# A Trainium2 decoder layer: high pieces of q and k stored once and loaded twice, x2 kept in rows until the end

## The chip, the cores and the metric

One core of one Trainium2 chip runs the whole program. The metric is the device time of one execution in microseconds. The kernel before takes 249.03 us, the median of three runs (247.94 to 249.05).

## The reference

A decoder layer for 4 batches of 512 rows of 256 values, with 16 heads of 16 values, float32:

```
qh, kh, vh = heads of x @ Wq, x @ Wk, x @ Wv              # [4, 16, 512, 16]
dist   = max(|qh|^2 - 2 qh.kh + |kh|^2, 0)
scores = exp(-gamma[h] * dist / sqrt(16)), kept strictly above the diagonal
x  = layernorm(x + concat_heads(scores @ vh) @ Wo)
x  = layernorm(x + tril(ctx @ ctx^T) @ x)
xq, wq = x, weight scaled by 448 / max|.| over the whole tensor, rounded to fp8 and back
x  = layernorm(x + xq @ wq^T + bias)
```

x after the second layernorm is called x2 here. Its maximum is taken over all four batches, so no value of x2 can be quantised before the last batch is through its second layernorm.

## The kernel before

The program works in periods. In period n TensorE computes the scores of batch n, finishes batch n-1 (Wo, both layernorms, the context product), and projects q and k of batch n+1. A head stage does the projections of batch 0 and 1, and period 0; a last period without scores closes batch 3, and the tail quantises x2 and does the feed-forward part. The order of the work is written out by hand for each engine (the functions `period` of TensorE, ScalarE, VectorE and GpSimd), and each engine runs its list in order, waiting on semaphores. SyncE (SP) issues all large DMAs from one queue, in the order of its own program; what stands behind a wait there waits too.

**Distances.** To keep float32 accuracy, q and k are split in two pieces, high (ScalarE, line 780 and near) and the rest (VectorE, line 989). One matmul must multiply high with high, high with rest and rest with high, so each head's operand is a stack of three blocks of 16 rows and 4 rows for the norms: k_stack holds high, high, rest and q_stack high, rest, high. A stack of 52 rows stands at partition 0 and another at partition 64 (z = 0 and 1). The pieces have their channels on the partitions, so they go through memory to be reordered: `top_out` (L280) and `rest_out` (L286) store a piece of 128 rows in piece_dram, which has three blocks per half of k or q, and `load` (L292, its DMAs at L305) reads 48 rows times the heads for each z. `top_out` writes the high piece into two of the three blocks, from a source that is broadcast. u counts the four pieces of a batch: 0 is k and 1 is q of the first half of the heads, 2 and 3 of the second half. `norms_out` (L308, L314) stores the norms, `norms_back` (L317, L324) loads two rows for each stack and z.

```
sp.dma_start(stack[HALF * z:HALF * z + NORM, c * QUAD + heads.start:c * QUAD + heads.stop, :].bitcast(F32),
             src[z][:, heads, :]).then_inc(landed or stack_ld[c], 16)
```

The head stage's order on SP (L352 to L363) is: stores of the first half, loads of k's first head and then its other heads, q's first head, norms of the first half, q's other heads, the context rows c_in (L361), Wo (L362), stores of the second half, its norms out, its loads, its norms back; then `stacks(1)` for batch 1, which for the first half waits only for TensorE's use of the stacks. In every later period `stacks` (L333) does the same, with x of the batch after (`rows_in`, L327) and the context rows (L331) at its end.

**A period's end.** The last work of period n on TensorE is: the last `attend` (L541), transposes of the context (L476), transposes of x2 of batch n-1 (`x2_transposed`, L600) into both banks of m_ps, and the context gram matrix (`context_gram`, L491) out of cT into the same banks, so it waits until both are evicted. VectorE's list there is: clamp 14 (L1006), the four writes of x2 (`ln_out`, L1054), its half of the context's eviction (L1012), clamp 15, its half of x2's eviction (L1059), the maximum (L1064). ScalarE evicts the other halves (L850 for x2). After the gram the next period begins with its first distances (`product`, L498), which wait for the stacks and the norms.

```
x2_transposed(n - 1, 0, scores)
x2_transposed(n - 1, 1, scores)
if scores:
    context_gram(n, 0)
    context_gram(n, 1)
```

**The tail.** After the maximum is spread (TensorE L731 and L733), TensorE adds residual and bias into all eight banks (L742). ScalarE scales the transposed x2 of each batch to bfloat16 (`near`, L945), VectorE's `quantise` makes the rounding constant of it in two bfloat16 steps (L1127, L1128) and adds it to the scaled x2 (L1130), and a subtraction takes it away again: for batches 0 and 2 on GpSimd (L1375), for 1 and 3 on VectorE (L1244). TensorE multiplies with the weight (L751), VectorE takes row statistics (L1248) and shifts (L1261), GpSimd the reciprocal roots (L1383), ScalarE closes the rows (L956), SP stores them (L379).

## Time and profile before

| | |
|---|---|
| median of three runs | 249.03 us (247.94 to 249.05) |
| the profiled execution | 249.83 us |
| its span, first to last instruction | 248.1 us |
| TensorE matmul busy | 206.2 us, 83% |
| TensorE weight loads busy | 136.7 us, 55% |
| VectorE busy | 160.1 us, 65% |
| ScalarE busy | 138.3 us, 56% |
| GpSimd busy | 108.6 us, 44% |
| SP's queue, share of 16 DMA engines | 53.0% |

The shares are means over stages with different limits: a head that ends at 66.5 us, three periods that end at 114.1, 160.2 and 198.9 us, and the last period with the tail, to 248.1 us. In the rows below, PE is TensorE's matmul, PEld its weight load, DVE VectorE, ACT ScalarE, POOL GpSimd; a letter q behind an engine's name is its sequencer (SPq issues the DMAs). L12 is line 12 of the kernel.

### The profile page before, as it was taken

How to read it: one execution, taken by the hardware profiler on the slowest of the kernel's cores; microseconds unless marked ns; L12 is line 12 of the kernel's file. 1: busy time of each engine (PE TensorE's matmuls, PEld its weight loads, DVE VectorE, ACT ScalarE, POOL GpSimd, SP SyncE). 2: the span in 40 equal slices, each digit the busy share in tenths (PEclk: the TensorE clock that was granted, in tenths of full speed). 3: DMA queues.
4: the chain of work that ended last, by engine and by line, in shares of the span. 5: the costliest groups of instructions: out<-in, count | busy, mean ns of one | idle time of the engine just before them, and what ended most of it. 6: DMA issues, size and time to landing. Idle time of an engine off the chain costs nothing.

```text
span 248.1 us, 4081 instructions
## 1 busy us (share of the span) xinstructions
PE 206.2 (83%) x1429; PEld 136.7 (55%) x1429; DVE 160.1 (65%) x263; ACT 138.3 (56%) x225; POOL 108.6 (44%) x186
## 2 busy tenths in 40 slices
PE   7894984899299999979999998999989888799150
PEld 7672742455268567546867574577555557654020
DVE  6845474189025976791597967337978517779992
ACT  3664785586157597616686774477864210061335
POOL 8101345145432447525433672273788152323632
PEclk9999799599889999999999999999999999999855
DMA  5987999898596058959903697692000000000207
GB/s 170 258 262 164 277 286 217 250 168 281 118 170 161 3 210 202 278 160 181 192 9 126 189 196 273 141 176 45 4 0 0 3 1 3 0 0 0 85 5 248
DMA packets 17602, 34.20 MB, mean 138 GB/s; under 512 B 1776, under 2 KB 9328, under 8 KB 16240
## 3 DMA queue, kind: packets, MB, share of 16 engines
q1 hardware_dynamic: 17008, 33.37, 53.0%
q10 hardware_dynamic: 576, 0.59, 0.7%
q8 instruction: 11, 0.18, 0.3%
q14 instruction: 7, 0.06, 0.1%
HBM read 18.75 MB, written 15.20 MB: 137 GB/s over the span
## 4 chain that ended last, share of the span: by engine, by line
PE 56%; DVE 15%; DMA 9%; issue 6%; ACT 6%; POOL 4%; SPq 2%; ACTq 1%; DVEq 0%; POOLq 0%
PE o_ps L541 12%; PE m_ps L491 7%; PE s_ps L498 7%; PE m_ps L555 6%; PE m_ps L456 4%; PE m_ps L590 4%; PE m_ps L410 4%; DMA q_stack<-norm_dram 3%; DMA piece_dram<-piece 3%; DVE x L1054 3%; DVE e_sb L1130 2%; POOL e_sb L1295 2%; DVE e_sb L1128 2%; ACT x2b L956 2%; DMA norm_dram<-n_piece 2%
## 5 line engine op out<-in xcount | busy, mean ns | idle before, releaser
L1006 DVE TENSOR_SCALAR e_sb<-e_sb,clamp_hi,clamp_lo 128x1280 f32<-128x1280 f32 x64 | 60.3, 976 | 52.9 <-ACT e_sb L817 52.9
L1295 POOL TENSOR_SCALAR_AFFINE_SELECT e_sb<-e_sb 128x384 f32<-128x384 f32 x64 | 47.1, 736 | 78.1 <-DVE e_sb L1006 78.0
L809 ACT ACTIVATE e_sb<-s_ps 128x1024 f32<-128x1024 f32 x32 | 33.1, 1034 | 24.8 <-PE s_ps L498 24.5
L541 PE MATMUL o_ps<-e_sb,v_sb 128*32 128x128 f32 (+3 forms) x512 | 39.3, 444 | 2.9 <-POOL e_sb L1298 2.9
L498 PE MATMUL s_ps<-q_stack,k_stack 52*128 52x512 f32 (+2 forms) x192 | 29.2, 368 | 12.2 <-DMA q_stack<-norm_dram 7.6
L498 PEld LDWEIGHTS s_ps<-q_stack,k_stack 52*128 52x128 f32 x192 | 20.4, 196 | 25.5 <-issue 15.4
L817 ACT ACTIVATE e_sb<-s_ps 128x1024 f32<-128x1024 f32 x32 | 33.6, 1050 | 0.0
L541 PEld LDWEIGHTS o_ps<-e_sb,v_sb 128*32 128x32 f32 x512 | 14.8, 111 | 24.7 <-issue 17.2
L1298 POOL TENSOR_SCALAR_AFFINE_SELECT e_sb<-e_sb 128x128 f32<-128x128 f32 x64 | 22.0, 344 | 0.0
L498 PE MATMUL z_ps<-q_stack,k_stack 52*128 52x256 f32 x64 | 21.6, 337 | 0.0
L813 ACT ACTIVATE e_sb<-z_ps 128x512 f32<-128x512 f32 x32 | 19.5, 610 | 0.0
L491 PE MATMUL m_ps<-cT 128*128 128x512 f32 (+3 forms) x64 | 18.5, 440 | 0.9 <-ACT x2T L850 0.9
L1313 POOL TENSOR_TENSOR rstd<-var_eps,neg_half 128x2 f32<-128x2 f32 x16 | 12.6, 792 | 12.0 <-DVE var_eps L1033 12.0
L555 PE MATMUL m_ps<-wo_sb,oT 128*128 128x256 f32 x64 | 15.3, 385 | 0.8 <-ACT oT L823 0.8
L850 ACT ACTIVATE x2T<-m_ps 128x512 f32 (+1 forms) x4 | 2.4, 598 | 23.9 <-PE m_ps L600 23.9
L590 PE MATMUL m_ps<-x,gram 128*128 128x256 f32 x60 | 14.7, 386 | 0.0
L491 PEld LDWEIGHTS m_ps<-cT 128*128 128x128 f32 x64 | 10.5, 190 | 7.5 <-issue 4.9
L555 PEld LDWEIGHTS m_ps<-wo_sb,oT 128*128 128x128 f32 x64 | 11.6, 190 | 2.7 <-issue 1.0
L498 PEld LDWEIGHTS z_ps<-q_stack,k_stack 52*128 52x128 f32 x64 | 12.6, 197 | 0.8
L1054 DVE TENSOR_SCALAR x<-y,stats,rstd 128x256 f32<-128x256 f32 x32 | 12.3, 438 | 0.5 <-POOL rstd L1313 0.3
L835 ACT ACTIVATE gram<-m_ps 128x512 f32<-128x512 f32 (+1 forms) x12 | 6.3, 526 | 10.9 <-PE m_ps L491 10.9
L1019 DVE TENSOR_TENSOR y<-m_ps,x2b 128x512 f32<-128x512 f32 x8 | 5.5, 692 | 10.3 <-PE m_ps L555 10.2
(176 smaller groups left out, 379.6 us busy)
## 6 DMA issues: line engine op xcount, KB each, us to landing
piece_dram<-piece SPq DMA_DIRECT2D x16, 512.0 KB, 7.0
k_stack<-piece_dram SPq DMA_DIRECT2D x14, 384.0 KB, 5.7
q_stack<-piece_dram SPq DMA_DIRECT2D x14, 384.0 KB, 7.9
piece_dram<-piece SPq DMA_DIRECT2D x16, 256.0 KB, 6.9
x2b<-in_x SPq DMA_DIRECT2D x4, 512.0 KB, 8.4
c_in<-in_ctx SPq DMA_DIRECT2D x4, 512.0 KB, 11.7
out_x<-x2b SPq DMA_DIRECT2D x8, 256.0 KB, 2.2
k_stack<-piece_dram SPq DMA_DIRECT2D x2, 288.0 KB, 5.8
```

The costliest lines, as they stand in the source:

```text
L491: last = mm(m_ps[i % 2][:, at:at + w], cT[:, k, j * P:(j + 1) * P], cT[:, k, j * P:S], start=(k == 0), stop=(k == C - 1))
L498: return mm(dst, k_stack[rows, n, j * P:(j + 1) * P], q_stack[rows, n, 0:w], start=True, stop=True)
L541: last = mm(o_ps[32 * q:32 * q + 32, 0:w], v_sb[:, j, head(n), :], e_sb[:, slot, KEY_AT[j]:KEY_AT[j] + w], start=(g % 2 == 0 and j == 3), ...
L555: last = mm(m_ps[p][:, (t % 2) * E:(t % 2 + 1) * E], oT[:, c, t * P:(t + 1) * P], wo_sb[:, c, :], start=(c == 0), stop=(c == C - 1))
L590: last = mm(m_ps[0][:, (t % 2) * E:(t % 2 + 1) * E], gram[:, at:at + P], x1[:, j, :], start=(j == 0), stop=(j == t))
L809: act_fn(e_sb[:, slot:slot + 2, 0:S], s_ps[0][:].rearrange("p (h s) -> p h s", h=2), ACT.Exp).then_inc(exp_done, 1)
L813: act_fn(e_sb[:, slot:slot + 2, 2 * S:PACK], z_ps[:].rearrange("p (h s) -> p h s", h=2), ACT.Exp).then_inc(exp_done, 1)
L817: act_fn(e_sb[:, slot:slot + 2, S:2 * S], s_ps[1][:].rearrange("p (h s) -> p h s", h=2), ACT.Exp).then_inc(exp_done, 1)
L1006: nc.vector.tensor_scalar(e, e, clamp_hi[:, head(h):head(h) + 1], clamp_lo[:, head(h):head(h) + 1], ALU.min, ALU.max).then_inc(clamped, 1)
L1054: nc.vector.tensor_scalar(dst[:, t, :], y[:, t, :], mean, rstd[:, t:t + 1], ALU.subtract, ALU.mult).then_inc(normed, 1)
L1295: g.affine_select(out=blocks, in_=blocks, compare_op=ALU.is_gt, fill=0.0, base=0, pattern=[[0, 3], [-1, P]], channel_multiplier=1)
L1298: g.affine_select(out=block0, in_=block0, compare_op=ALU.is_gt, fill=0.0, base=0, pattern=[[-1, P]], channel_multiplier=1).then_inc(masked, 1)
```

## The change

It has two parts. The first concerns the pieces: piece_dram has two blocks per half instead of three, `top_out` stores the high piece once, and `load` issues four DMAs where it issued two. For q and each z one DMA reads both blocks (high, rest) into 32 rows, a second reads the high block again into 16 rows. For k one DMA reads the high block into 32 rows, from a source that is broadcast over a leading dimension of two, and a second reads the rest into 16 rows. The waits for the stacks count twice as far. In the head stage both first heads and the first half's norms are loaded before the other heads, and c_in and Wo behind the second half's norms.

The second part concerns x2: it gets its own rows for every batch, and x2T, its transposes in the periods, their evictions and the gram's waits for them go. VectorE evicts the context and does clamp 15 before it writes x2. In the tail TensorE transposes x2 of batches 0 to 2 before the maximum, batch 3 later, into banks from which `near` (now two operations per batch) and the rounding read directly. Rounding is split into `magics`, `totals` and `differences`; the subtraction of batches 0, 1 and 3 is done by VectorE, that of batch 2 by GpSimd once all four rounding constants are there. The residual matmuls are spread between the products.

```diff
@@ constants and tensors
 BLOCKS = 3
-TOP_AT = (slice(0, 2), slice(0, 3, 2))
-REST_AT = (slice(2, 3), slice(1, 2))
...
-        piece_dram = nc.dram_tensor("piece_dram", [B * 2 * C, BLOCKS, P, S], F32).ap()
+        piece_dram = nc.dram_tensor("piece_dram", [B * 2 * C, 2, P, S], F32).ap()
...
-        x2 = sb("x2", [P, T, E])
+        x2 = sb("x2", [P, B * T, E])
...
-        x2T = sb("x2T", [P, C, B * S])
...
+        x2T_at = [banks[0:2], banks[2:4], banks[6:8], banks[2:4]]
+        closed = [banks[n] for n in (4, 5, 0, 1, 6, 7, 2, 3)]
@@ SyncE
             def top_out(pb, u):
...
-                sp.dma_start(piece_dram[cell_of(pb, u)].rearrange("a i p s -> p (a i) s")[:, TOP_AT[u % 2], :],
-                             piece[:, u, 0:1, :].bitcast(F32).to_broadcast([P, 2, S])).then_inc(piece_st[u], 16)
+                sp.dma_start(piece_dram[cell_of(pb, u)].rearrange("a i p s -> p (a i) s")[:, 0:1, :],
+                             piece[:, u, 0:1, :].bitcast(F32)).then_inc(piece_st[u], 16)
...
-                src = piece_dram[cell_of(pb, u)].rearrange("a i (d z h) s -> z (a i d) h s", z=2, h=QUAD)
+                src = piece_dram[cell_of(pb, u)].rearrange("a i (d z h) s -> z (a i) d h s", z=2, h=QUAD)
+                at = slice(c * QUAD + heads.start, c * QUAD + heads.stop)
+                many = heads.stop - heads.start
                 for z in range(2):
-                    sp.dma_start(stack[HALF * z:HALF * z + NORM, c * QUAD + heads.start:c * QUAD + heads.stop, :].bitcast(F32),
-                                 src[z][:, heads, :]).then_inc(landed or stack_ld[c], 16)
+                    row = HALF * z
+                    if u % 2:
+                        sp.dma_start(stack[row:row + 2 * D, at, :].bitcast(F32),
+                                     src[z][:, :, heads, :]).then_inc(landed or stack_ld[c], 16)
+                        sp.dma_start(stack[row + 2 * D:row + 3 * D, at, :].bitcast(F32),
+                                     src[z][0, :, heads, :]).then_inc(landed or stack_ld[c], 16)
+                    else:
+                        sp.dma_start(stack[row:row + 2 * D, at, :].bitcast(F32),
+                                     src[z][0:1, :, heads, :].to_broadcast([2, D, many, S])).then_inc(landed or stack_ld[c], 16)
+                        sp.dma_start(stack[row + 2 * D:row + 3 * D, at, :].bitcast(F32),
+                                     src[z][1, :, heads, :]).then_inc(landed or stack_ld[c], 16)
...
             load(0, 0, True, slice(0, 1), stack_first)
-            load(0, 0, True, slice(1, QUAD))
             load(0, 1, True, slice(0, 1), stack_first)
             norms_back(0, 0, 32)
+            load(0, 0, True, slice(1, QUAD))
             load(0, 1, True, slice(1, QUAD))
-            sp.dma_start(c_in[:], ctx_rows[:, 0:T, :]).then_inc(c_in_ld, 16)
-            sp.dma_start(wo_sb[:], Wo.rearrange("(c p) n -> p c n", p=P)).then_inc(wo_in, 16)
...
             norms_back(0, 1)
+            sp.dma_start(c_in[:], ctx_rows[:, 0:T, :]).then_inc(c_in_ld, 16)
+            sp.dma_start(wo_sb[:], Wo.rearrange("(c p) n -> p c n", p=P)).then_inc(wo_in, 16)
@@ TensorE, periods
-                if i < 2 and n:
-                    pe.wait_ge((x2T_act, x2T_dve)[i], past(n))
...
-                else:
-                    idled(22)
-                x2_transposed(n - 1, 0, scores)
-                x2_transposed(n - 1, 1, scores)
-                if scores:
                     context_gram(n, 0)
...
@@ TensorE, end
-            idled(4)
+            x2_transposed(0)
+            x2_transposed(1)
+            pe.wait_ge(added, past(4 * B))
+            x2_transposed(2)
+            idled(6, z_ps)
...
             pe.wait_ge(ident_scaled, 1)
-            for n in range(B * T // 2):
...
+            residual(0)
+            pe.wait_ge(quant_parts, 1)
+            residual(1)
             pe.wait_ge(quant, 1)
...
+            quantised(0)
+            pe.wait_ge(quant_parts, 2)
+            x2_transposed(3)
+            quantised(1)
+            pe.wait_ge(quant_parts, 3)
+            residual(2)
+            quantised(2)
+            pe.wait_ge(quant_parts, 4)
+            pe.wait_ge(biased, past(B))
+            residual(3)
+            quantised(3)
@@ ScalarE
-            def x2_transposed(b):
-                act.wait_ge(x2T_mm, 2 * b + 1)
-                act_fn(x2T[:, 0, bass.ds(S * b, S)], m_ps[0][:], ACT.Copy).then_inc(x2T_act, 1)
...
             def near(b):
-                act_fn(x2_near[:, b], x2T[:, :, b * S:(b + 1) * S], ACT.Copy, scale=fin[:, 2:3]).then_inc(scaled, 1)
+                act.wait_ge(x2T_mm, b + 1)
+                for c in range(C):
+                    last = act_fn(x2_near[:, b, c], x2T_at[b][c], ACT.Copy, scale=fin[:, 2:3])
+                last.then_inc(scaled, 1)
@@ VectorE
-            def x2_transposed(b):
-                dve.wait_ge(x2T_mm, 2 * b + 2)
-                nc.vector.tensor_copy(x2T[:, 1, bass.ds(S * b, S)], m_ps[1][:]).then_inc(x2T_dve, 1)
...
                 if scores:
                     clamp(n, 14)
+                    ctx_transposed(n)
+                    clamp(n, 15)
                 ln_out(n - 1, 1, 0)
...
                 ln_out(n - 1, 1, 1)
                 if scores:
-                    ctx_transposed(n)
-                    clamp(n, 15)
-                    x2_transposed(n - 1)
                     largest(n - 1)
...
-            quantised(0)
-            quantised(1)
+            for b in range(2):
+                magics(b)
+                totals(b)
+                differences(b)
             rows_seen(0)
             rows_seen(1)
+            magics(2)
+            totals(2)
             shifted(0)
-            quantised(2)
+            magics(3)
+            totals(3)
             shifted(1)
-            quantised(3)
+            differences(3)
             rows_seen(2)
@@ GpSimd
-            quantised(0)
             for n in range(B * T // 2):
                 rows = slice(2 * n, 2 * n + 2)
                 if n == 2:
-                    quantised(2)
+                    pool.wait_ge(quant_parts, 3)
+                    pool.wait_ge(magic_set, 4)
+                    g.tensor_tensor(x2q[:, 2], total[:, 2], magic[:, 2], ALU.subtract).then_inc(x2_pool, 1)
```

## Rows read from the trace of the kernel before

**Rows 1.** The page: the span, TensorE's clock and the DMA share in 40 slices

```profile
span 248.1 us, 4081 instructions
...
PEclk9999799599889999999999999999999999999855
DMA  5987999898596058959903697692000000000207
```

**Rows 2.** The chain of waits, 8 to 70 us (start us, us, what)

```profile
16.32 4.95 DMA norm_dram<-n_piece
...
26.29 7.73 DMA piece_dram<-piece
...
35.77 8.59 DMA q_stack<-norm_dram
...
62.05 4.48 issue
```

**Rows 3.** The chain of waits, end of period 1, 100 to 128 us

```profile
106.35 1.59 DVE x L1054 x4
...
108.07 0.64 PE m_ps L600 x4
...
108.83 0.61 ACT x2T L850
...
109.57 4.55 PE m_ps L491 x16
114.13 0.79 PE s_ps L498 x5
```

**Rows 4.** Windows: A:B length, each engine's busy us, PEclk, DMA share, GB/s

```profile
64.36:64.60 0.24, 0.00 (x0) 0.00 (x0) 0.00 (x0) 0.00 (x0) 0.24 (x2) 1.00 0.11 43
35.00:42.00 7.00, 4.94 (x46) 2.77 (x46) 3.95 (x5) 4.75 (x8) 2.74 (x6) 1.00 0.99 176
58.00:60.00 2.00, 2.00 (x14) 1.33 (x16) 2.00 (x3) 1.73 (x4) 1.15 (x2) 1.00 1.06 404
```

**Rows 5.** Timeline of SP's issues, 60 to 114 us (start, us, what, count)

```profile
62.90 0.54 SPq L324 DMA_DIRECT2D k_stack<-norm_dram  x2
...
93.51 0.82 SPq L305 DMA_DIRECT2D k_stack<-piece_dram  x2
...
109.35 0.92 SPq L305 DMA_DIRECT2D k_stack<-piece_dram  x2
...
112.50 0.40 SPq L327 DMA_DIRECT2D x2b<-in_x  x1
```

**Rows 6.** SP's waits: us in total, times, longest us

```profile
SPq L283 <- ACT piece L780: 42.3, 4, 20.0
```

**Rows 7.** Timeline of VectorE, 103 to 110 us

```profile
105.48 0.95 DVE L1006 TENSOR_SCALAR e_sb<-e_sb,clamp_hi,clamp_lo 128x1280 f32<-128x1280 f32 x1 [0.71 <-ACT e_sb L817]
...
107.85 0.68 DVE L1012 COPY cT<-m_ps 128x512 f32<-128x512 f32 x1
```

**Rows 8.** The page's DMA issues: count, KB each, us from issue to landing

```profile
x2b<-in_x SPq DMA_DIRECT2D x4, 512.0 KB, 8.4
```

**Rows 9.** The chain of waits, beginning of period 2: x's first transposes

```profile
127.25 0.63 PE m_ps L395 x4
```

**Rows 10.** Timeline of the tail, 219 to 234 us

```profile
219.66 4.27 ACT L945 ACTIVATE e_sb<-x2T,fin 128x1024 bf16<-128x1024 f32 x4 [1.85 <-DVE fin L1233]
...
221.30 0.43 DVE L1128 TENSOR_SCALAR e_sb<-e_sb 128x1024 bf16<-128x1024 bf16 x1
...
223.26 2.24 POOL L1375 TENSOR_TENSOR e_sb<-e_sb 128x1024 bf16<-128x1024 f32 x1 [4.36 <-DVE e_sb L1130]
...
223.55 2.23 DVE L1128 TENSOR_SCALAR e_sb<-e_sb 128x1024 bf16<-128x1024 bf16 x1
...
227.27 1.22 DVE L1244 TENSOR_TENSOR e_sb<-e_sb 128x1024 bf16<-128x1024 f32 x1
...
233.03 2.23 DVE L1128 TENSOR_SCALAR e_sb<-e_sb 128x1024 bf16<-128x1024 bf16 x1
```

More of the change, by code:

```diff
@@ L593, in attend_context, with x2_transposed, idled @@
                     last.then_inc(xat_mm, 1)
-            def x2_transposed(b, c, scores):
-                if scores:
-                    pe.wait_ge((cT_act, cT_dve)[c], b + 2)
+            def x2_transposed(b):
                 pe.wait_ge(normed, 8 * b + 8)
-                for t in range(T):
-                    last = tr(m_ps[c][:, t * P:(t + 1) * P], x2[:, t, c * P:(c + 1) * P], ident[:])
+                for c in range(C):
+                    for t in range(T):
+                        last = tr(x2T_at[b][c][:, t * P:(t + 1) * P], x2[:, T * b + t, c * P:(c + 1) * P], ident[:])
                 last.then_inc(x2T_mm, 1)
-            def idled(times):
+            def idled(times, bank=s_ps[1]):
                 for _ in range(times):
-                    tr(s_ps[1][:, 0:P], ident[:], ident[:])
+                    tr(bank[:, 0:P], ident[:], ident[:])
             def period(n, scores, prep):
@@ L733, in _, with residual, quantised @@
             mm(banks[4][:, 0:1], ones_row, top, start=True, stop=True).then_inc(amax_spread, 1)
-            idled(8)
-            pe.wait_ge(ident_scaled, 1)
-            for n in range(B * T // 2):
-                if n == 2 * (B - 1):
-                    pe.wait_ge(biased, past(B))
-                    pe.wait_ge(x2T_act, past(B))
-                    pe.wait_ge(x2T_dve, past(B))
-                mm(banks[n][:, :], ident_s, x2b[:, 2 * n:2 * n + 2, :], start=True, stop=False)
-            pe.wait_ge(quant, 1)
-            for n in range(B * T // 2):
-                b = n // 2
-                if n % 2 == 0:
-                    pe.wait_ge((x2_even, x2_odd)[b % 2], b // 2 + 1)
-                for t in range(2):
-                    at = (2 * n + t) % T * P
-                    for c in range(C):
-                        last = mm(banks[n][:, t * E:(t + 1) * E], x2q[:, b, c, at:at + P], wqT[:, c, :],
-                                  start=False, stop=(t == 1 and c == C - 1))
-                last.then_inc(ffn_mm, 1)
+            def residual(b):
+                for n in (2 * b, 2 * b + 1):
+                    mm(closed[n], ident_s, x2b[:, 2 * n:2 * n + 2, :], start=True, stop=False)
+            def quantised(b):
+                pe.wait_ge(*((x2_pool, 1) if b == 2 else (x2_quant, (1, 2, 0, 3)[b])))
+                for n in (2 * b, 2 * b + 1):
+                    for t in range(2):
+                        at = (2 * n + t) % T * P
+                        for c in range(C):
+                            last = mm(closed[n][:, t * E:(t + 1) * E], x2q[:, b, c, at:at + P], wqT[:, c, :],
+                                      start=False, stop=(t == 1 and c == C - 1))
+                    last.then_inc(ffn_mm, 1)
+            pe.wait_ge(ident_scaled, 1)
+            residual(0)
+            pe.wait_ge(quant_parts, 1)
+            residual(1)
+            pe.wait_ge(quant, 1)
+            quantised(0)
[9 more added lines that the diff above has]
+            quantised(3)
         @block.scalar
@@ L944, in near, with closing @@
             def near(b):
-                act_fn(x2_near[:, b], x2T[:, :, b * S:(b + 1) * S], ACT.Copy, scale=fin[:, 2:3]).then_inc(scaled, 1)
+                act.wait_ge(x2T_mm, b + 1)
+                for c in range(C):
+                    last = act_fn(x2_near[:, b, c], x2T_at[b][c], ACT.Copy, scale=fin[:, 2:3])
+                last.then_inc(scaled, 1)
+            def closing(n):
+                act.wait_ge(shift_ready, n + 1)
+                for t in range(2):
+                    at = 2 * n + t
+                    act_fn(x2b[:, at, :], closed[n][:, t * E:(t + 1) * E], ACT.Identity, bias=shift[:, at:at + 1],
+                           scale=row_rstd[:, at:at + 1]).then_inc(normed, 1)
             near(0)
@@ L949, in _ @@
             near(2)
-            act.wait_ge(x2T_dve, past(B))
             near(3)
-            for n in range(B * T // 2):
-                act.wait_ge(shift_ready, n + 1)
-                for t in range(2):
-                    at = 2 * n + t
-                    act_fn(x2b[:, at, :], banks[n][:, t * E:(t + 1) * E], ACT.Identity, bias=shift[:, at:at + 1],
-                           scale=row_rstd[:, at:at + 1]).then_inc(normed, 1)
+            closing(0)
+            for n in range(1, B * T // 2):
+                closing(n)
         @block.vector
@@ L1171, in quantise_weight @@
                 dve.wait_ge(scale_dve, 1)
-                near, tmp = (x2T[:, 0, h * S // 2:(h + 1) * S // 2].bitcast(BF16).rearrange("p (c e) -> p c e", c=C) for h in range(2))
+                near, tmp = (y[:, h, :].bitcast(BF16).rearrange("p (c e) -> p c e", c=C) for h in range(2))
                 link(nc.vector.tensor_scalar(near, wT, fin[:, 3:4], None, ALU.mult))
-                t = x2T[:, 1, 0:S].rearrange("p (c e) -> p c e", c=C)
-                link(quantise(wT, fin[:, 3:4], near, tmp, t))
+                t = y[:, 2:4, :]
+                link(magic_of(near, tmp))
+                link(rounded([wT[:, c] for c in range(C)], fin[:, 3:4], tmp, t))
                 nc.vector.tensor_tensor(wqT[:], t, tmp, ALU.subtract).then_inc(quant, 1)
```

64 lines of the change are left out of this document (28 added, 36 removed).

## The prediction

> **What bounds the kernel now.** I read the page first: how long the span is, and where the DMA engines' share and TensorE's clock stand in each slice [rows 1]. The DMA line is at 7 to 9 for most of the first 62 us and near 0 from about 174 us on; the clock falls in slices 5, 8, 11 and 12 and in the last three. So there are three stages with different limits. Up to 66.5 us TensorE waits for memory: in the chain of waits stand the first norm store, a piece store, norm loads of 8.59 us, and 4.48 us of TensorE idling up to 66.53 [rows 2]. TensorE also stands still before 44.4, where the 8.59 us end. In the three periods after it the chain is TensorE, and at each period's end it leaves TensorE for VectorE, which writes x2, for the transposes of x2 and for their eviction [rows 3]. From 199 us on DMA is idle and VectorE sets the pace.
>
> The windows give the price of a byte [rows 4]. With loads of 48 rows alone in flight, all sixteen engines are busy (0.99) and move 176 GB/s. Stores run at 404 GB/s. Norm loads, alone in their window, keep a share of 0.11, which is 1.8 engines, busy at 43 GB/s, so 24 GB/s for an engine that works alone and 49 for two. A norm load has two rows, in SBUF and in memory: it goes to two engines. The 48-row load is spread over all.
>
> **The change, part by part.** I cost it against the profiled execution: 248.1 us of span, 249.83 with what lies around it, 0.8 above the median of the runs, 249.03.
>
> *The stores.* Each of 16 high-piece stores shrinks by 256 KB, 0.65 us at 404 GB/s. In the periods they lie beside TensorE's work. In the head eight of them are in the queue before batch 1's first norms: -5.2 us.
>
> *The loads.* A pair (k and q of one half, both z) was four loads of 384 KB, at 176 GB/s 8.9 us. It becomes eight: the q rows (32), the k rows that are read twice (32 in SBUF, in memory a leading dimension of two with step 0, then 16), and four of 16 rows. q's two blocks of 16 rows follow one another with one step, as three did before, so I count them as 32 rows on all engines. The twice-read k rows are the question. No load of this trace has 32 on one side and 2 on the other. One bound is sixteen engines (nearest row: the 48-row load), the other is two (the norm load, whose memory side also leads with two). I take two: the parts must be equal on both sides, 2 is the largest number that divides both 2 and 32, and two rows do go to two engines here [rows 4]. The Trainium skill, DMA: Bandwidth & Descriptors, section Rules for kernel authors, speaks against the change in the same way: an outermost dimension of c below 16, a leading zero-stride broadcast above all, confines the DMA to at most c engines. By that rule the sum is the one below; by the 48-row load alone it would be the first rival's.
>
> On two engines one such load, 256 KB or 262,144 bytes, takes 262,144 / 49 GB/s = 5.4 us, two of them 10.7. These engines carry their sixteenth of the pair's other 1 MB too: 64 KB, 2.7 us at 24 GB/s, 6.0 at the crowded 11 (176/16). A pair is thus complete after 13.4 to 16.7 us against 8.9: +4.5 to +7.8, middle +6.1. Everything that is queued behind goes through the same two engines (stores, norms, x), since each takes its sixteenth.
>
> *Head.* Before TensorE can start batch 1, three pairs pass: batch 0's first half (first heads and rest), its second half, batch 1's first half. TensorE waited there already, so the delay is all path: 3 x 6.1 = +18.4, less the stores' 5.2. The context (512 KB) and Wo loads are moved behind the second half's norms; the context transposes come straight after the distances that these norms release, so 0 to 2 us, I take 1. Wo is used only before batch 1: nothing while that waits for its norms. Norm loads before the rest of the heads let the first distances start earlier, by at most the 4.95 us of the norm store [rows 2], but the second distances wait for the rest, which is now later: nothing. Sum +14.2 (+8.3 to +20.2).
>
> *SP's queue.* 36 more loads at 0.41 us (0.82 for two) [rows 5] are 15 us. In the periods SP waits 42.3 us for the first piece alone [rows 6], which covers them; in the head it waits for landings that are now later. Behind SP's waits stand the stores and norm stores, counted below. Without that cover each 1 us of issuing would be 1 us on the norms.
>
> *Periods 1 and 2, end.* The wait for x2's transposes and two evictions go; the gram needs only the context's eviction, which VectorE now does ahead of a clamp and four x2 writes. That eviction ended 108.53 [rows 7], now behind the clamp before it at about 107.1, so the gram can start at 107.2 instead of 109.57: -2.4 us [rows 3]. What is late next are the norms. The first-half pair is issued at 93.51 [rows 5]; with 13.4 to 16.7, and four stores of 0.65 behind it, the norm stores get through at 109.5 to 112.8 and land about 1 later; norm loads need 3.6 us from their issue to the distances (62.90 to 66.53, [rows 2, 5]). That makes 114.1 to 117.4, where before 114.13 stands: the 2.4 are lost, and up to 3.3 more.
> *Their beginning.* The second half's pair and x come at 109.35 and 112.50; x lands 8.4 after its issue [rows 5, 8], at 120.9, and is wanted at 127.25 [rows 9]: slack 6.3. The loads are now issued 2.5 us ahead of the period (3.6 less four issues of 0.27) instead of 4.8, so 4.0 is left against +4.5 to +7.8: +0.5 to +3.8. A period: +0.5 to +7.1, middle +4; two: +8.
> *Period 3* loads nothing for a next batch: -2.4 in full.
>
> *Tail.* The transposes of batches 0 to 2 (four take 0.64, [rows 3], so 24 some 4 us) replace idle matmuls while VectorE finishes batch 3: nothing; if they ran over, the maximum behind them would be late by as much. Batch 3's stand where TensorE waits for the differences. ScalarE's first scaling is two evictions of 0.61 instead of 4.27/4 [rows 3, 10]: +0.15. VectorE's bf16 step took 0.43, but 2.23 when GpSimd's subtraction ran beside it, twice [rows 10]: the first subtraction goes to VectorE (+1.22) and the second waits until the last bf16 step is done: -3.6. Sum -2.2. The new waits hold up residual matmuls on TensorE and the later pairs' rstds on GpSimd; row statistics and shifts wait for those, and VectorE is busy with batch 3's rounding then: nothing. Trace: the collision hits the bf16 step; the subtraction of 1.22 never ran beside GpSimd's. The Trainium skill, SBUF — State Buffer, section SBUF: two separate sides, says a VectorE operation with two SBUF inputs and a GpSimd operation that reads SBUF exclude each other for the whole instruction. By that rule VectorE's last subtraction waits some 0.7 us, and the tail gives -1.5. I take -2.
>
> **Sum:** +14.2 + 8 - 2.4 - 2 = +17.8, so 267.6 on the profiled 249.83, and **267 us** as a median. Ends: +8.3 + 1.0 - 2.4 - 2.2 = +4.7 (254) and +20.2 + 14.2 - 2.4 - 1.3 = +30.7 (280).
>
> **Rivals.**
> 1. *All sixteen engines carry the twice-read rows*: the change does what it says. The loads stay at 8.9 us a pair, so head -5.2 + 1, three periods -2.4 each, tail -2: 236 us, faster. For it: the SBUF side has 32 rows. Against it: the norm loads. It decides as soon as those loads run on eight engines or more (1.3 us instead of 5.4).
> 2. *Two engines, but hidden*: the pair runs at 13.4, fourteen engines run ahead, and the 6.3 us of slack and the 20.6 us between 93.51 and 114.13 take it. Head +8 (its low end), the periods' three gains of 2.4 kept, tail -2: 249 + 8 - 7 - 2 = 248 us. For it: the DMA line has slices at 0 to 5 in the periods [rows 1]. Against: the head has no slack.
> 3. *q on two engines too*: per pair another 2 x (5.4 - 1.5) = +7.8, three in the head and four in the periods: +54, 321 us. Only if its two blocks aren't taken as one.
>
> **The numbers.** Forecast 0.68 (267), rival 1 0.20 (236), rival 2 0.08 (248), rival 3 0.04 (321). About 0.5% is what a measurement of this kernel tells from no change. Rival 2 ends near no change, so it is split: 0.03, 0.03 and 0.02. Slower: 0.68 + 0.04 + 0.03 = 0.75; same 0.03; faster 0.20 + 0.02 = 0.22. The forecast's own range is 254 to 280. With both signs open, the range for 8 in 10 reaches down to rival 1's middle: 236 to 283.
>
> **What the profile after would show.** Right: the DMA share falls in the first 100 us while TensorE's waits before the distances get longer; distances of batch 1 begin at about 81 us; a twice-read k load takes over 5 us to land; periods 1 and 2 take about 4 us more. In the tail no bf16 step of 2.2 us, and no x2 transposes between the context's and the gram. Wrong: k loads landing in 2 to 3 us, or batch 1 beginning before 66 us.

## The result, and the profile after

The changed kernel takes **309.86 us**, the median of four runs (308.72 to 311.38), beside 249.04 us of the kernel before on the same chip: a ratio of 1.246, 95% interval 1.239 to 1.254. The forecast was 267, the range 236 to 283. The direction was right, the size was not: the loss is over three times what was forecast. Single runs of one and the same kernel can take over 1.5% longer than its fastest; the medians below include such runs, the ratios leave them out.

The page's first two sections, as in [rows 1]:

```profile
span 307.0 us, 4047 instructions
...
PE   7975194199129729999098099993597899896681
...
PEclk9997579569956968999669769998599799998958
DMA  5838175447129310392086102671461000000026
```

The span grew by 58.9 us, and the DMA share fell: slices at 0 to 3 now stand between slices at 4 to 9 through the first two thirds. Fewer bytes move (30.02 MB instead of 34.20), and the engines move them less together. TensorE's granted clock falls to 5 or 6 tenths of full speed, at or near the lower of its two levels, mostly in or just behind the slices in which TensorE does least (the row PE shows its busy tenths). What it waited for stands in the list of its waits (us in total, times, longest); first those of the kernel before, then those after:

```profile
PE s_ps L498 <- DMA q_stack<-norm_dram: 7.6, 2, 4.3
...
PE s_ps L498 <- issue: 4.5, 1, 4.5
```

```profile
PE s_ps L506 <- DMA q_stack<-norm_dram: 45.4, 6, 12.0
PE m_ps L405 <- DMA x2b<-in_x: 16.4, 2, 8.6
PE s_ps L506 <- DMA q_stack<-piece_dram: 8.3, 1, 8.3
```

12.1 us before, 70.1 after. The difference is 58.0, nearly the 58.9 of the span. It is not the whole account: TensorE is also busy 12.3 us longer (218.5 against 206.2), with fewer matmuls but at a mean granted clock of 0.847 instead of 0.944, and its other idle time shrank by 11.4. The main loss is the waits for memory. The chain of waits after, in order of time (start, us, what), answers to [rows 2]:

```profile
55.70 7.95 DMA piece_dram<-piece
...
73.07 14.13 DMA norm_dram<-n_piece
...
88.10 2.02 DMA q_stack<-norm_dram
...
93.91 19.21 DMA x2b<-in_x
...
140.11 10.58 DMA norm_dram<-n_piece
...
222.94 15.78 DMA q_stack<-norm_dram
```

Read what is late there: a norm store of 32 KB takes 14.13 us, x 19.21 where its median was 8.4 [rows 8], a norm load 15.78. They are small or were quick before; each is what stands in the queue *behind* a pair of loads. Two windows over one pair of the head (its loads are issued from 63.73 to 67.89) show the pair itself; the columns are those of [rows 4]:

```profile
66.00:75.00 9.00, 9.00 (x69) 5.23 (x67) 7.55 (x16) 7.90 (x11) 2.58 (x6) 0.99 0.93 229
75.00:84.00 9.00, 3.21 (x37) 1.41 (x35) 2.73 (x3) 1.08 (x3) 5.76 (x12) 0.95 0.14 51
```

For 9 us all engines work (0.93), then for 9 us a share of 0.14 is busy: 2.2 of sixteen engines.

The stages, each from its first distances to the next one's (starts of the matmuls that read the stacks), and the last attention of batch 3 to the end of the span:

| stage | before | after | difference | forecast |
|---|---|---|---|---|
| up to batch 1's distances | 66.53 | 90.20 | +23.7 | +14.2 (8.3 to 20.2) |
| period 1 | 47.53 | 63.59 | +16.1 | +4 (0.5 to 7.1) |
| period 2 | 46.08 | 64.64 | +18.6 | +4 (0.5 to 7.1) |
| period 3, to its last attention | 38.8 | 41.5 | +2.8 | -2.4 |
| last period and tail | 49.2 | 47.0 | -2.2 | -2 (-2.2 to -1.3) |

### The profile page after: what moved, and what is told of

Its sections match the earlier page's. It is cut to its first block, busy times and chain, and to the rows that moved or that the text cites. A ratio compares the mean times of both kernels' runs of the same rounds, so it can differ in the third digit from the quotient of the medians.

```text
span 307.0 us, 4047 instructions
## 1 busy us (share of the span) xinstructions
PE 218.5 (71%) x1401; PEld 141.4 (46%) x1401; DVE 155.3 (51%) x260; ACT 136.9 (45%) x225; POOL 106.7 (35%) x185
## 2 busy tenths in 40 slices
DMA packets 15879, 30.02 MB, mean 98 GB/s; under 512 B 2100, under 2 KB 9652, under 8 KB 14516
## 4 chain that ended last, share of the span: by engine, by line
DMA 42%; PE 22%; SPq 16%; DVE 9%; ACT 4%; issue 4%; POOL 1%; ACTq 0%; DVEq 0%
DMA x2b<-in_x 14%; DMA norm_dram<-n_piece 12%; DMA q_stack<-norm_dram 7%; DMA piece_dram<-piece 7%; PE o_ps L549 6%; PE s_ps L506 3%; PE m_ps L420 3%; PE m_ps L598 3%; SPq L379 3%; SPq L334 2%; SPq L310 2%; SPq L308 2%; DVE e_sb L1139 2%; ACT x2b L964 2%; SPq L313 2%
## 5 line engine op out<-in xcount | busy, mean ns | idle before, releaser
L506 PE MATMUL s_ps<-q_stack,k_stack 52*128 52x512 f32 (+2 forms) x192 | 32.9, 407 | 53.7 <-DMA q_stack<-norm_dram 45.4
L506 PEld LDWEIGHTS s_ps<-q_stack,k_stack 52*128 52x128 f32 x192 | 23.7, 224 | 67.9 <-DMA q_stack<-norm_dram 31.5
L549 PE MATMUL o_ps<-e_sb,v_sb 128*32 128x128 f32 (+3 forms) x512 | 44.8, 492 | 0.5 <-POOL e_sb L1317 0.5
L506 PE MATMUL z_ps<-q_stack,k_stack 52*128 52x256 f32 x64 | 24.2, 378 | 0.0
L499 PE MATMUL m_ps<-cT 128*128 128x512 f32 (+3 forms) x64 | 18.5, 440 | 0.6 <-DVE cT L1028 0.6
L405 PE MATMUL m_ps<-ident,x2b 128*128 128x128 f32 x32 | 6.1, 352 | 16.4 <-DMA x2b<-in_x 16.4
L506 PEld LDWEIGHTS z_ps<-q_stack,k_stack 52*128 52x128 f32 x64 | 14.2, 222 | 0.6
L499 PEld LDWEIGHTS m_ps<-cT 128*128 128x128 f32 x64 | 10.5, 190 | 7.3 <-issue 4.7
L989 DVE TENSOR_TENSOR xT_low<-m_ps,xT_high 128x512 fp32r<-128x512 f32 x8 | 5.3, 686 | 16.8 <-ACT xT_high L781 16.7
L957 ACT ACTIVATE e_sb<-s_ps,fin 128x512 bf16<-128x512 f32 x6 | 3.7, 687 | 22.0 <-DVE fin L1242 17.3
L405 PEld LDWEIGHTS m_ps<-ident,x2b 128*128 128x128 f32 x32 | 4.9, 182 | 18.0 <-DMA x2b<-in_x 17.2
L781 ACT ACTIVATE xT_high<-m_ps 128x512 fp32r<-128x512 f32 x8 | 4.6, 596 | 19.2 <-PE m_ps L405 19.2
## 6 DMA issues: line engine op xcount, KB each, us to landing
x2b<-in_x SPq DMA_DIRECT2D x4, 512.0 KB, 12.3
```

What stands on the lines that cost most here:

```text
L499: last = mm(m_ps[i % 2][:, at:at + w], cT[:, k, j * P:(j + 1) * P], cT[:, k, j * P:S], start=(k == 0), stop=(k == C - 1))
L506: return mm(dst, k_stack[rows, n, j * P:(j + 1) * P], q_stack[rows, n, 0:w], start=True, stop=True)
L549: last = mm(o_ps[32 * q:32 * q + 32, 0:w], v_sb[:, j, head(n), :], e_sb[:, slot, KEY_AT[j]:KEY_AT[j] + w], start=(g % 2 == 0 and j == 3), ...
```

## The experiments

A pair's time below runs from the issue of its first load to its last landing. The trace also keeps a landing record per load and engine: a load that all sixteen share leaves sixteen records, a norm load of two rows leaves three, and a norm store of eight rows leaves nine. Counted per pair from batch 0's second half on:

```
kernel            loads  records  a pair, us
before              4       64    10.3 to 11.6
x2_only             4       64    10.8 to 12.2
two_heads           8      128    10.8 to 11.8
reordered           8      128    11.3 to 12.1
two_plain          10      160    12.3 to 13.2
three_plain        12      192    12.5 to 14.2
half_broadcast      9      131    17.2 to 18.8
broadcast_last      8      102    17.8 to 20.4
after               8      102    19.9 to 21.9
loads_only          8      102    19.7 to 22.0
leading_two         8      102    19.9 to 21.8
broadcast_alone     2        6    12.8 to 14.6
plain_alone         4       64     5.8 to  7.0
```

102 is six loads with sixteen records and two with three. The two are the twice-read k rows: broadcast_alone has only them, and 6 records. So q's 32 rows did go to all sixteen engines.

**two_plain**, the suspected cause taken away:

```diff
-   sp.dma_start(stack[row:row + 2 * D, at, :].bitcast(F32),
-                src[z][0:1, :, heads, :].to_broadcast([2, D, many, S])).then_inc(landed or stack_ld[c], 16)
+   for i in range(2):
+       sp.dma_start(stack[row + i * D:row + (i + 1) * D, at, :].bitcast(F32),
+                    src[z][0, :, heads, :]).then_inc(landed or stack_ld[c], 16)
...
-   pe.wait_ge(stack_ld[c], 128 * (b + 1))
+   pe.wait_ge(stack_ld[c], 160 * (b + 1))
```

> The changed kernel, but the twice-read k rows come by two plain loads of 16 rows for each z instead of one load with a broadcast leading dimension of two; same bytes, 10 loads a pair instead of 8. Theory (the broadcast load sits on two DMA engines, at the crowded 650 ns per 8 KB while others run, and everything queued behind it waits for these two): all sixteen engines share the pair, 9 to 10 us instead of 20; distances of batch 1 begin at 62 to 68 us instead of 90.2, and the kernel takes 234 to 246 us. Rival A (it is the number of DMAs and SP's time to issue them): two more DMAs a pair, so over 305 us. Rival B (it is the new order of the head): the head stays at 80 to 90 us, the periods recover, 260 to 285 us.

Measured: 251.08 us beside 251.41, ratio 0.997 (0.991 to 1.002). The 60 us are gone with one load's form, and more loads than after do no harm of that size: rival A falls, and rival B too, since the head's order is still the new one. But 251 is not 234 to 246, batch 1 begins at 70.78 and not by 68, and a pair takes 12.3 to 13.2 us and not 9 to 10: with sixteen engines the change, in this form, still gains nothing as a whole. A window while such a pair runs, and one of the kernel reordered (below) for comparison:

```profile
54.00:63.00 9.00, 9.00 (x69) 5.24 (x67) 7.66 (x16) 8.00 (x11) 2.62 (x7) 1.00 1.02 150
```

```profile
49.00:57.00 8.00, 8.00 (x62) 4.53 (x55) 6.98 (x15) 7.14 (x11) 2.81 (x7) 1.00 1.00 186
```

All engines are busy in both, but with loads of 16 rows they move 150 GB/s, with 32 and 16 rows 186, with 48 rows 176 [rows 4]. The figure depends on the window: others with all engines busy gave 155 and 162 for two_plain (36 to 46 and 101 to 110 us) and 168 and 198 for the kernel before (49 to 57 and 96 to 103). So the 16-row loads are slower; 32 and 16 rows can't be told from 48.

**x2_only**, the second part of the change alone. Beside the changed kernel:

```diff
-        piece_dram = nc.dram_tensor("piece_dram", [B * 2 * C, 2, P, S], F32).ap()
+        piece_dram = nc.dram_tensor("piece_dram", [B * 2 * C, BLOCKS, P, S], F32).ap()
...
-                    pe.wait_ge(stack_ld[c], 128 * (b + 1))
+                    pe.wait_ge(stack_ld[c], 64 * (b + 1))
```

with `top_out`, `rest_out`, `load` and the head's order those of before.

> The kernel before with the x2 part of the change alone (stores, loads and the head's order as before). Theory: the x2 part gives what the prediction says of it, 2.4 us in period 3 and 2 in the tail in full, of the 2.4 in periods 1 and 2 nothing to all, as the norms allow: 239 to 245 us. Rival (x2's part costs as well, since the transposes come late): 249 us or more.

Measured: 244.86 beside 251.41, ratio 0.973 (0.962 to 0.984). Period 1 takes 45.91, period 2 45.66, period 3 with the rest 83.92 (before 47.53, 46.08, 87.97). The last is 4.05 less than before, where 2.4 and 2 were forecast, and the ends of periods 1 and 2 add 2.0. This part is a gain.

**loads_only**, the first part alone. Beside the kernel before:

```diff
-        piece_dram = nc.dram_tensor("piece_dram", [B * 2 * C, BLOCKS, P, S], F32).ap()
+        piece_dram = nc.dram_tensor("piece_dram", [B * 2 * C, 2, P, S], F32).ap()
...
-                    pe.wait_ge(stack_ld[c], 64 * (b + 1))
+                    pe.wait_ge(stack_ld[c], 128 * (b + 1))
```

with `top_out`, `rest_out` and `load` those of the changed kernel, and the head's order that of before.

> The kernel before with the smaller stores and the new loads alone, the head's order and the x2 part as before. Theory: the whole loss and nothing of the gains of period 3 and the tail, 310 to 318 us; distances of batch 1 begin within 3 us of 90.2. Rival B (the head's order is what costs): 290 us or less, batch 1 from 75 to 80 us.

Measured: 311.64 beside 251.41, batch 1 at 89.68. As the theory says: the whole loss is there with the old order of the head. Of the second part's gain some is left beside it: from batch 3's first distances to the end, after takes 88.6 us and loads_only 91.0.

**two_plain_order**, two_plain with these lines put back:

```diff
             load(0, 0, True, slice(0, 1), stack_first)
+            load(0, 0, True, slice(1, QUAD))
             load(0, 1, True, slice(0, 1), stack_first)
             norms_back(0, 0, 32)
-            load(0, 0, True, slice(1, QUAD))
             load(0, 1, True, slice(1, QUAD))
+            sp.dma_start(c_in[:], ctx_rows[:, 0:T, :]).then_inc(c_in_ld, 16)
+            sp.dma_start(wo_sb[:], Wo.rearrange("(c p) n -> p c n", p=P)).then_inc(wo_in, 16)
...
             norms_back(0, 1)
-            sp.dma_start(c_in[:], ctx_rows[:, 0:T, :]).then_inc(c_in_ld, 16)
-            sp.dma_start(wo_sb[:], Wo.rearrange("(c p) n -> p c n", p=P)).then_inc(wo_in, 16)
```

> As two_plain, but with the head's order of the kernel before (batch 0's other k heads ahead of q's first head and of the norms; context rows and Wo ahead of the second half's stores). Theory: the order is worth 0 to 2 us either way, so within 2 us of two_plain. Rival B (the new order costs): faster than two_plain by over 5 us.

Measured: 251.74 us, from 245.91 to 254.15 in four runs, beside two_plain's 251.08. The medians lie within 2 us, as the theory has it, but one run, 245.91, lies below all ten of two_plain (248.46 to 255.14). So it stays open whether the new order costs nothing or up to some 5 us; it does not cost the 60.

**reordered**, the change without its broadcast:

```diff
-   sp.dma_start(piece_dram[cell_of(pb, u)].rearrange("a i p s -> p (a i) s")[:, 0:1, :],
+   sp.dma_start(piece_dram[cell_of(pb, u)].rearrange("a i p s -> p (a i) s")[:, u % 2:u % 2 + 1, :],
...
-   sp.dma_start(piece_dram[cell_of(pb, u)].rearrange("a i p s -> p (a i) s")[:, 1:2, :],
+   sp.dma_start(piece_dram[cell_of(pb, u)].rearrange("a i p s -> p (a i) s")[:, 1 - u % 2:2 - u % 2, :],
...
+   sp.dma_start(stack[row:row + 2 * D, at, :].bitcast(F32),
+                src[z][:, :, heads, :]).then_inc(landed or stack_ld[c], 16)
+   sp.dma_start(stack[row + 2 * D:row + 3 * D, at, :].bitcast(F32),
+                src[z][u % 2, :, heads, :]).then_inc(landed or stack_ld[c], 16)
```

> The changed kernel with another order of the blocks: k is stacked high, rest, high and q rest, high, high, so both come by one load of 32 rows out of both blocks and one of 16 rows, no broadcast, eight loads a pair. Theory (the loss is the two engines; what remains is that loads of 16 rows run slower than loads of 48): a pair takes 11.3 to 12.5 us from first issue to last landing, between 11 with 48-row loads and 12.6 with plain 16-row ones; kernel 244 to 250 us. Rival (with sixteen engines the smaller stores pay, as the first rival of the prediction had it): pair 9 to 10 us, kernel 240 us or less.

Measured: 244.91 beside 252.16, ratio 0.977 (0.966 to 0.989), pairs of 11.3 to 12.1: as the theory says. Beside x2_only (0.973) it shows that the first part of the change, freed of its two engines, is worth nothing that these runs can tell from zero, to about 1%.

**three_plain**, x2_only with each 48-row load cut in three:

```diff
-   sp.dma_start(stack[HALF * z:HALF * z + NORM, c * QUAD + heads.start:c * QUAD + heads.stop, :].bitcast(F32),
-                src[z][:, heads, :]).then_inc(landed or stack_ld[c], 16)
+   for i in range(BLOCKS):
+       sp.dma_start(stack[HALF * z + i * D:HALF * z + (i + 1) * D, c * QUAD + heads.start:c * QUAD + heads.stop, :].bitcast(F32),
+                    src[z][i * D:(i + 1) * D, heads, :]).then_inc(landed or stack_ld[c], 16)
```

> As x2_only (three blocks, high piece stored twice), but each 48-row load is cut into three loads of 16 rows. Beside x2_only it prices the cutting, beside two_plain the smaller stores. Theory: cutting costs 1.5 us a pair and the smaller stores give back 0.65 us each in the head: pair 12.5 to 13.5 us, kernel 251 to 258 us. Rival (the stores are worth nothing, or cutting is free): kernel within 1 us of two_plain, or of x2_only.

Measured: 264.53, ratio 1.052 (1.038 to 1.066): more than the theory says, and far from the rival's two_plain or x2_only. A pair took 12.5 to 14.2 us, hardly over the expectation, yet periods 1 and 2 take 49.74 and 50.26 us against 45.91 and 45.66 of x2_only. TensorE waits 21.2 us for norms there, against 9.5 in x2_only, so the periods are no longer TensorE's. Beside two_plain this kernel has the larger stores, two more loads a pair and the old order of the head; which of them costs the 13 us was not taken apart.

**two_heads**, x2_only with each 48-row load cut by heads:

```diff
+   for part in ((heads,) if landed or heads.start else (slice(0, QUAD // 2), slice(QUAD // 2, QUAD))):
+       sp.dma_start(stack[HALF * z:HALF * z + NORM, c * QUAD + part.start:c * QUAD + part.stop, :].bitcast(F32),
+                    src[z][:, part, :]).then_inc(landed or stack_ld[c], 16)
```

> As x2_only, but each 48-row load of four heads is cut into two loads of 48 rows and two heads (4 KB a row instead of 8). Theory (it is the rows of a load that count, not the number of loads): pair 10.3 to 12 us, kernel 243 to 248 us. Rival (each further load costs): pair over 12.5 us, kernel 249 us or more.

Measured: 244.16 and 240.25 us, pairs of 10.8 to 11.8. One lies within the 243 to 248 expected, the other below it, and the rival's 249 is not reached. Eight loads of 48 rows cost no more than four. What made two_plain and three_plain slower is thus more likely their 16 rows than their number of loads, though ten and twelve loads of more rows were not run.

**half_broadcast**, two_plain with the broadcast kept for z = 0:

```diff
+   if z == 0:
+       sp.dma_start(stack[row:row + 2 * D, at, :].bitcast(F32),
+                    src[z][0:1, :, heads, :].to_broadcast([2, D, many, S])).then_inc(landed or stack_ld[c], 16)
+   else:
        for i in range(2):
...
```

> As two_plain, but the broadcast load is kept for z = 0 and only z = 1 takes two plain loads. Theory (while the other fourteen engines still run, a packet of 8 KB takes 650 ns on the two, afterwards 311 ns; the others run about 10 us a pair, stores included): the two engines have 26 packets instead of 40, 16 of them in those 10 us, so a pair takes 13.5 to 15.5 us, much less than the half way of 16.3 to 16.9, and the kernel 253 to 265 us. Rival (each broadcast load costs a fixed time of its own): half of the loss, 275 to 285 us.

Measured: 288.10 us, pairs of 17.2 to 18.8. A miss for the theory's numbers, and above the rival's: one broadcast load a pair costs more (251 to 288) than the second adds (288 to 310), not less. In the pair issued at 60.06 the broadcast's last record stands at 72.96, so its 16 packets took some (12.9 - 1) / 16 = 0.74 us each and not 0.65, and the ten packets behind it took until 77.42. The ten crowded microseconds are there, but they hold no slack for a broadcast:

```profile
62.00:72.00 10.00, 10.00 (x74) 5.69 (x77) 8.98 (x17) 8.86 (x13) 3.71 (x8) 1.00 1.00 185
72.00:80.00 8.00, 2.06 (x32) 0.78 (x24) 1.56 (x2) 0.19 (x1) 4.62 (x12) 0.89 0.27 100
```

**leading_two**, reordered with a gap between k's blocks, so that they can't be read as one dimension:

```diff
-   piece_dram = nc.dram_tensor("piece_dram", [B * 2 * C, 2, P, S], F32).ap()
+   piece_dram = nc.dram_tensor("piece_dram", [B * 2 * C, BLOCKS, P, S], F32).ap()
...
-                src[z][:, :, heads, :]).then_inc(landed or stack_ld[c], 16)
+                src[z][0:BLOCKS - u % 2:2 - u % 2, :, heads, :]).then_inc(landed or stack_ld[c], 16)
```

> As reordered, but k's two blocks stand as the first and the third of three in memory, so its 32-row load reads a leading dimension of two with a real step (no broadcast, no row read twice by it); q's blocks stay side by side. Theory (what confines the load is the leading dimension of two that can't be merged, whatever its step): two engines, 20 to 22 us a pair, kernel 296 to 312 us. Rival (the step of 0, the same rows read twice at once, is what confines or slows it): pair 11 to 12.5 us, kernel 243 to 250 us.

Measured: 310.46, ratio 1.242 (1.234 to 1.251), 102 records a pair. Its windows repeat those of after:

```profile
66.00:75.00 9.00, 9.00 (x68) 5.10 (x65) 7.24 (x15) 7.52 (x12) 2.58 (x6) 0.93 0.93 217
75.00:84.00 9.00, 3.96 (x42) 2.02 (x40) 3.45 (x4) 1.82 (x3) 5.77 (x12) 1.00 0.20 72
```

Nothing is read twice by this load, and it loses the same 60 us. What confines it is the leading dimension of two on the memory side. That is the rule of the Trainium skill, DMA: Bandwidth & Descriptors, section Rules for kernel authors, and these runs agree with it.

**broadcast_last**, the changed kernel with q's loads ahead of k's and the broadcasts behind all:

```diff
-                load(pb, 0, False)
                 load(pb, 1, False)
+                load(pb, 0, False)
...
+                if u % 2 == 0:
+                    for z in range(2):
+                        sp.dma_start(stack[HALF * z:HALF * z + 2 * D, at, :].bitcast(F32),
+                                     src[z][0:1, :, heads, :].to_broadcast([2, D, many, S])).then_inc(landed or stack_ld[c], 16)
```

> The changed kernel with the two broadcast loads behind the other six of each pair (q first, then k's rest rows, then the broadcasts). Theory (a packet of 8 KB on the two engines takes 650 to 750 ns while the other engines run beside it and 311 ns alone; with the broadcasts last only the stores run beside them): 8 packets at 700 ns and 32 at 311 to 400 ns, 16 to 19 us a pair instead of 20 to 22, kernel 280 to 297 us. Rival (the price is that of the loads themselves, wherever they stand in the pair): 20 us or more, kernel 303 us or more.

Measured: 303.87 and 308.67 us. The pairs became shorter, 17.8 to 20.4 instead of 19.9 to 21.9, the kernel hardly: the theory's 280 to 297 is missed, and the rival's 303 came, though not with its pairs. In the profiled run (308.67) part of the gain went in the head: with q's loads in front, batch 0's first distances begin at 30.97 instead of 24.43, and batch 1's at 93.79 instead of 90.20. Periods 1 and 2 were 0.5 and 1.0 us shorter; where the rest of the 2 us a pair went was not found.

**x_first**, the changed kernel with x ahead in the queue:

```diff
                 norms_back(pb, 0)
+                if more:
+                    rows_in(pb + 1)
                 load(pb, 2, False)
                 load(pb, 3, False)
                 norms_back(pb, 1)
-                if more:
-                    rows_in(pb + 1)
```

> The changed kernel with x of the batch after next in the queue ahead of the second half's loads instead of behind them (periods 1 and 2). Theory (what waits stands behind the two engines in their queues, and x starts the next pieces): x lands 8 us or more earlier, TensorE's wait for x of 16.4 us falls below 4, the next pieces and loads move up, periods 1 and 2 take 54 to 59 us instead of 63.6 and 64.6, kernel 292 to 302 us. Rival (x is late because all transfers are slow, or TensorE's wait only moves to the second half's stacks): periods 61 us or more, kernel 304 us or more.

Measured: 292.62 beside 250.5, periods 1 and 2 in 54.29 and 54.69 us, all as the theory says. TensorE no longer waits for x; the page's DMA issues say why (KB each, median us to landing), first after, then x_first:

```profile
x2b<-in_x SPq DMA_DIRECT2D x4, 512.0 KB, 12.3
```

```profile
x2b<-in_x SPq DMA_DIRECT2D x4, 512.0 KB, 4.5
```

The same 512 KB, with only its place in the queue changed.

**reordered_x_first**, the same edit in reordered:

> As reordered, with x ahead of the second half's loads. Theory (with sixteen engines x lands before TensorE wants it, and the periods are TensorE's): within 2 us of reordered, 243 to 247 us. Rival (x still waits there): 241 us or less.

Measured: 244.65, reordered 244.91: nothing that these runs can tell, as expected.

**broadcast_alone** and **plain_alone**, the disputed load by itself; q's loads and that of k's rest rows get the condition, and plain_alone has two_plain's loop in place of the broadcast:

```diff
+                        if first:
                             sp.dma_start(stack[row + 2 * D:row + 3 * D, at, :].bitcast(F32),
                                          src[z][1, :, heads, :]).then_inc(landed or stack_ld[c], 16)
...
-                        pe.wait_ge(stack_ld[c], 128 * (b + 1))
+                        pe.wait_ge(stack_ld[c], 128 + 32 * b)
```

> The changed kernel, but from batch 1 on the loads of q's rows and of k's rest rows are left out (those rows keep what batch 0 left), so that a pair is the two broadcast loads alone. Theory (two engines at 311 ns for a packet of 8 KB when nothing runs beside them; the other 8 us of a pair's 20 are the crowd): 32 packets a pair, 10.5 to 13 us from first issue to last landing. Rival (the two engines slow each other, as they read the same rows at once, and the crowd has no part in it): 17 us or more.

> As broadcast_alone, with two plain loads of 16 rows in place of each broadcast load (the same rows left out, the same bytes). Theory: sixteen engines, four packets each, 4 to 6 us a pair. Rival (bytes and places in SBUF set the time, not the number of engines): as long as broadcast_alone.

Both kernels leave out loads, so their results are not the layer's, and only the pairs' times bear on the question. Measured: 265.7 and 241.34 us in one run each; 12.8 to 12.9 us a pair in the first halves (13.6 to 14.6 in the second, where norms, x and context follow), against 5.8 to 7.0. The first expectation holds for the first halves, and the rival's 17 is not reached in either. So 7 to 8 of a pair's 20 us come with the other loads. Not all of them are the crowd's: each of the two engines also carries 64 KB of those loads, 2.7 us at 24 GB/s [rows 4], which leaves an estimated 4 to 5. Of plain_alone's six pairs four lie within 4 to 6, two above.

## Why the prediction was wrong

**Right in kind.** The twice-read k rows went to two engines and q's 32 rows to sixteen, as the records show; rival 3 came near in time (321) with a mechanism that did not happen. The first broadcast of the pair in the windows above landed 11.5 us after its issue (63.73 to 75.19), over the 5 us that the prediction named as the sign, and the DMA share fell as it said.

**The step that failed** is the pair: "A pair is thus complete after 13.4 to 16.7 us against 8.9". It took 19.9 to 21.9 against 10.3 to 11.6, so +8.8 to +10.5, pair by pair, and not +4.5 to +7.8. "Two of them 10.7" is nearly right when nothing runs beside them: broadcast_alone took 12.8. The crowded 11 GB/s of an engine was set against the 64 KB of "their sixteenth" alone. It holds for all that the two engines carry as long as the other fourteen run, and those run for 9 us of loads and stores. Each of the two has 320 KB, or 327,680 bytes, in a pair; in 9 us at 11 GB/s it moves 99,000 of them, and the remaining 229,000 at the 24 GB/s of an engine alone [rows 4] take 9.5: 18.5 us, and about 1 from the first issue to the first byte. The records of the pair agree: the first broadcast took its 11.5 us in the crowd, and the second landed 4.7 us after the load between them (75.79 to 80.47), when the others were done. This sum is an estimate made afterwards, and it is not exact: the same terms give some 15 us for half_broadcast (208 KB on each of the two), where 17.2 to 18.8 were measured. That the two engines are the cause is shown by two_plain, reordered and leading_two; how much slower they run in the crowd is known only to that accuracy.

**The head** follows from it: with 3 x 9.5 in place of 3 x 6.1 its sum is 28.5 - 5.2 + 1 = +24.3, and +23.7 was measured. That it comes so near is partly luck, as the 5.2 for smaller stores can't be confirmed: from the second half's first distances to batch 1's, x2_only takes 20.70 us and reordered 20.45, and reordered reaches batch 1 only 2.1 us before the kernel before (64.43 against 66.53).

**The periods** failed in the same way. x was said to have 4.0 us left against the pair's +4.5 to +7.8; it landed 22.9 us into period 1 (113.12 against 90.20), and it is wanted 13.1 us in [rows 3, 9]. x_first shows what that costs: 9.3 and 10.0 us a period. At the period's end the norms are late by the next pair. x starts the projections that fill that pair, so the two delays add up: the loads of batch 2 are issued 37.5 us into period 1 (127.69), before 27.0 [rows 2, 5].

**Period 3** was costed at "-2.4 in full", because it loads nothing for a next batch. It loads its own second half, at its beginning: that is the norm load of 15.78 us in the chain. The gain at its end is there, but not the period's. The chain now goes from the last attention before it straight to the gram, with no x2 transposes between:

```profile
254.88 0.43 PE o_ps L549 x12
255.32 0.09 issue
255.40 4.55 PE m_ps L499 x16
```

**The tail** gave 2.2 of the 2.2 summed. Its timeline answers to [rows 10]:

```profile
283.86 1.23 DVE L1258 TENSOR_TENSOR e_sb<-e_sb 128x1024 bf16<-128x1024 f32 x1
...
285.45 0.43 DVE L1135 TENSOR_SCALAR e_sb<-e_sb 128x1024 bf16<-128x1024 bf16 x1
...
293.57 2.13 POOL L1397 TENSOR_TENSOR e_sb<-e_sb 128x1024 bf16<-128x1024 f32 x1 [2.38 <-DVE e_sb L1135]
...
294.78 0.93 DVE L1275 SCALAR_TENSOR_TENSOR shift<-y,row_rstd 128x2 f32<-128x2 f32 x1
...
295.64 1.21 DVE L1258 TENSOR_TENSOR e_sb<-e_sb 128x1024 bf16<-128x1024 f32 x1
```

No bf16 step takes 2.23 us any more. VectorE's small shift beside GpSimd's subtraction takes 0.93 us instead of 0.16, and its own subtraction, next in its list, begins at 295.64, where GpSimd's ends (295.70). So the wait of some 0.7 us that the prediction works out by the Trainium skill, SBUF — State Buffer, section SBUF: two separate sides, is there, on the shift ahead of the subtraction. The agreement with 2.2 is partly luck: 1.6 us of it fall behind the start of ScalarE's first scaling (219.66 before, 280.19 after, to the ends of the spans), near the 1.5 worked out by that rule, and 0.5 before it, in the last period, for which the sum had nothing.

**The first rival**, that with sixteen engines the change gains 13 us, fell as well. reordered is that case, and its gain of 2% is about that of x2_only. Its pairs take 11.3 to 12.1 us, not less than before.

## What to carry to other kernels

Look at both sides of a DMA for its leading dimension: here a leading dimension of two that can't be merged went to two engines, eight rows left the records of eight, and 16, 32 and 48 rows went to sixteen. The price of few engines is paid by everything behind it in the queue, down to norms of 16 KB. Change the order of the blocks, so that what is read lies side by side, before reading with a broadcast. And price a slow transfer at the rate that it gets while others run, then follow each thing that is queued behind it to the work that waits for it: two delays that start each other add up.

## What was not expected of the hardware

SP's own issue of a DMA can take long. In the changed kernel's timeline of SP:

```profile
43.75 8.56 SPq L379 DMA_DIRECT2D wo_sb<-in_L_attn_Wo  x1
...
94.36 7.40 SPq L341 DMA_DIRECT2D c_in<-in_ctx  x1
```

An issue of x takes 0.40 us [rows 5]. Both stand behind a pair that two engines are still carrying. In two_plain, where all sixteen carry the pair, the issue of Wo at the same place is short:

```profile
39.33 0.51 SPq L380 DMA_DIRECT2D wo_sb<-in_L_attn_Wo  x1
```

What the long issue costs by itself isn't shown. It stands in the chain of waits of after, but loads_only, which issues Wo earlier (3.93 us there, and two stores behind it 2.73 and 3.21), reaches batch 1 at 89.68 instead of 90.20.

Loads of 16 rows moved 150 to 162 GB/s with all engines busy, in windows where loads of 48 rows, or of 32 and 16, moved 168 to 198. Why 16 rows are slower was not tried.
